# Sum tiles spread evenly between the w1 tiles of a transformer block's gated stage

**Profiler page.** One profiled execution on the slowest core, in us unless ns is written; L12 is line 12 of the kernel. 1 busy time (PEld: TensorE's weight loads), 2 busy tenths in 40 slices (PEclk: granted clock), 3 DMA queues, 4 the chain that ended last, 5 costly groups with the idle time before them and its releaser, 6 DMA issues.

```text
span 1339.9 us, 18596 instructions; the slowest of 8 cores (1333.4 to 1339.9 us)
## 1 busy us (share of the span) xinstructions
PE 1272.4 (95%) x6824; PEld 616.3 (46%) x6824; DVE 832.1 (62%) x1200; ACT 458.5 (34%) x562; POOL 80.9 (6%) x150
## 2 busy tenths in 40 slices
PE   4999999999979889899999999999999999999996
PEld 1344556666655334344444444444444444444443
DVE  0222467777784436577766676766794388585864
ACT  0031478877887553633123232230100400000005
POOL 4000000000010000101000000000000010000000
PEclk9999999999999999899999999999999999999999
DMA  9999999999789998899867777675452964435326
GB/s 151 174 246 280 314 276 266 281 277 269 242 265 338 322 336 266 280 330 342 282 244 251 274 256 286 244 248 215 146 201 69 308 244 149 157 135 172 126 87 253
DMA packets 47761, 321.52 MB, mean 240 GB/s; under 512 B 5296, under 2 KB 5552, under 8 KB 11824
## 3 DMA queue, kind: packets, MB, share of 16 engines
q1 hardware_dynamic: 26640, 188.12, 42.2%
q0 software_dynamic: 21024, 132.13, 33.5%
HBM read 324.42 MB, written 16.78 MB: 255 GB/s over the span
## 4 chain that ended last, share of the span: by engine, by line
PE 84%; DMA 9%; DVE 3%; issue 2%; ACT 1%; POOL 1%; DVEq 0%; ACTq 0%; SPq 0%; POOLq 0%
PE ps L905 40%; PE ps L1102 22%; PE ps L413 7%; DMA ST<-w_sb 5%; PE ps L473 4%; PE ps L514 4%; DMA X<-xT 4%; PE ps L369 3%; PE ps L353 3%; PE ps L683 1%; DVE QNX L588 0%; DVE XR L536 0%; ACT PT L487 0%; DVE ACC L319 0%; ACT XB L666 0%
## 5 line engine op out<-in xcount | busy, mean ns | idle before, releaser
L905 PE MATMUL ps<-XT,QNL 128*128 128x512 bf16 x2048 | 442.4, 379 | 0.0
L905 PEld LDWEIGHTS ps<-XT,QNL 128*128 128x128 bf16 x2048 | 200.4, 98 | 241.4
L1102 PE MATMUL ps<-W2Q,G 128*128 128x512 bf16 x1376 | 297.5, 379 | 0.9 <-DVE G L928 0.6
L1102 PEld LDWEIGHTS ps<-W2Q,G 128*128 128x128 bf16 x1376 | 134.5, 98 | 163.7 <-issue 1.8
L487 ACT ACTIVATE PT<-ps 128x768 bf16<-128x768 f32 (+3 forms) x176 | 148.6, 867 | 79.1 <-PE ps L473 75.0
L588 DVE SCALAR_TENSOR_TENSOR QNL<-ST,SM,QNL 128x1024 bf16<-128x1024 f32 x128 | 164.4, 1285 | 13.7 <-DVE QNL L586 0.5
L918 ACT ACTIVATE SIL<-ps,SM 128x512 f32<-128x512 f32 x52 | 35.7, 687 | 297.0 <-PE ps L905 284.3
L316 ACT ACTIVATE ST<-ST 128x1024 f32<-128x1024 f32 (+1 forms) x79 | 108.1, 1369 | 69.7 <-DMA ST<-w_sb 69.5
L413 PE MATMUL ps<-X,WQ 128*128 128x512 bf16 x512 | 130.2, 379 | 0.8 <-DVE RCA L533 0.8
L588 DVE SCALAR_TENSOR_TENSOR W2Q<-W2F,SM,W2Q 128x1024 bf16<-128x1024 f32 x88 | 110.9, 1260 | 9.2
L905 PE MATMUL ps<-XT,QNE 128*128 128x512 bf16 x416 | 95.9, 391 | 13.0 <-DVE QNE L588 10.5
(11 more groups left out here) (73 smaller groups left out, 878.6 us busy)
## 6 DMA issues: line engine op xcount, KB each, us to landing
ST<-w_sb SPq DMA_DIRECT2D x167, 1024.0 KB, 11.0
W2F<-w_sb POOLq DMA_DIRECT2D x80, 1024.0 KB, 7.4
X<-xT POOLq DMA_DIRECT2D x16, 512.0 KB, 51.3
WQ<-wq_sb POOLq DMA_DIRECT2D x16, 512.0 KB, 12.1
XR<-xq POOLq DMA_DIRECT2D x8, 1024.0 KB, 35.8
x1spill<-XR POOLq DMA_DIRECT2D x8, 1024.0 KB, 24.8
out<-X SPq DMA_DIRECT2D x7, 1024.0 KB, 4.1
W2F<-w_sb POOLq DMA_DIRECT2D x8, 768.0 KB, 6.3
```

Source lines behind the costliest of these rows:

```text
L905: t = put("pe", lambda e, ec=ec: e.matmul(bank(b), qn(k)[:, ec * 128:(ec + 1) * 128], XT[:, ec * 1024 + hf * 512:ec * 1024 + (hf + 1) * 51 ...
L1102: return put("pe", lambda e: e.matmul(bank(t), G[hc][:, t * 128:(t + 1) * 128], W2Q[j % 5][:, hl * 512:(hl + 1) * 512], start=(hc == 0), s ...
```

**Starting point.**

| what | value |
|---|---|
| timed runs, us | 1335.76, 1499.0, 1522.67 (median 1499.0) |
| profiled execution, us | 1341.49 |
| its span on the slowest core, us (cores: 1333.4 to 1339.9) | 1339.9 |
| TensorE busy | 1272.4 us (95%) |
| VectorE busy | 832.1 us (62%) |
| ScalarE busy | 458.5 us (34%) |
| chain that ended last: share of TensorE / DMA / VectorE | 84% / 9% / 3% |
| TensorE waiting in L905 for VectorE's QNE and QNX tiles | 10.5 us and 4.5 us |

**Reference program.**

```python
def ternary_quant(w):
    s = jnp.mean(jnp.abs(w))
    q = jnp.clip(jnp.round(w / s), -1.0, 1.0) * s
    return w + jax.lax.stop_gradient(q - w)
...
h1 = jnp.einsum('bsd,hd->bsh', x, ternary_quant(w1))     # x: (4, 2048, 2048)
h3 = jnp.einsum('bsd,hd->bsh', x, ternary_quant(w3))     # hidden 5461
g = jax.nn.silu(h1) * h3
return jnp.einsum('bsh,dh->bsd', g, ternary_quant(w2))
```

**Modification.** Only the list `LATE` differs. Its sum stays 25. After w1 3 there are three sum tiles instead of four, after w1 4 to w1 14 one and two in turn instead of two (and one or none towards the end), after w1 15 one instead of none, and the five kept tiles after w1 16 as before.

```diff
         EARLY = [3, 2, 6]
-        LATE = [4, 2, 2, 2, 2, 2, 2, 2, 1, 1, 0, 0, 0, 5]
+        LATE = [3, 1, 2, 1, 2, 1, 2, 1, 2, 1, 2, 1, 1, 5]
```

**Estimate beforehand.** The prediction took the weight loads, not TensorE, to bound the w1 stage. Filling the hole starts w3 5 to 8 us earlier, less about 1 us for a slower clock: from 1335.8 to about 1330 us, range 1322 to 1339.

**Outcome.** The kernel now needs 0.5% less time.

| | before | after |
|---|---|---|
| timed, median of 5 runs, us | 1335.76 | 1328.04 |
| ratio | 1 | 0.995 (95% interval 0.9932 to 0.9968) |
| span of the profiled execution's slowest core, us | 1339.9 | 1325.7 |
| TensorE busy, us | 1272.4 | 1266.3 |
| instructions | 18596 | 18596 |

The ratio compares undisturbed runs alone, so the median of 1499.0 us that the first three runs before gave plays no part. The change is worth about 6.6 us, half a per cent.

What follows compares the result with a forecast made beforehand.

Steps and rivals of the forecast that it cites:

- The predicted time: Whole kernel: about 1330 us, counted from 1335.8, range 1322 to 1339; chance 0.96 of staying within 2%.
- An earlier end of TensorE's waits alone gives nothing.: w1 stage: time saved per tile on TensorE comes back as idle time before w3.
- The weight loads set the pace, not TensorE: w1 stage: DMA is full at 338 GB/s up to 520 us; the win is the hole in the load stream.
- The hole's size and cause: Loads, 520 to 540 us: about 7 us lost, from w1 tiles rushing late and the last single sum behind SiLU evacuations.
- TensorE stays close behind the loads with 2.5 tiles for each w1 tile: w1 stage: 2.5 tiles load in about 7.8 us against TensorE's 6.9, so ScalarE isn't held up and the queue stays full.
- About 1 us for a slower clock after the longer idle stretch: TensorE at w3: about 1 us taken off the 5 to 8 us by which w3 starts earlier.
- The gain reaches the end: From w3 on: TensorE runs without gaps, so w3's earlier start shortens the whole kernel.

**Why the size was right and the reason only half of it.**

In this stage TensorE multiplies the w1 tiles, while the sum tiles of w3 come through the same load queue between them and ScalarE sums them; w3 can be used only when all of it is summed.

The main cause, stated outright: before the change two chains ended the w1 stage at the same moment, 140.0 and 140.2 us after its first unit. One was TensorE, held up by 12.0 us of waits for w1 tiles that came behind two sum tiles each (three loads at 338 GB/s take 9.3 us, the matmuls of one w1 tile 6.9 us). The other was the load queue, which stood still for a while because its last single sum tile was summed late. The even spread cures both: TensorE is done at 126.1 us, the last sum at 132.3 us, and w3 starts 7.8 us earlier (means over the 8 cores of one profiled execution of each kernel). The timed runs gave 0.995 of before (0.9932 to 0.9968), about 6.6 us.

- *The predicted time.* 1330 us was forecast and 1328.04 us measured. The forecast start of w3, 5 to 8 us earlier, held too: 7.8 us between the two profiled executions.
- *"An earlier end of TensorE's waits alone gives nothing."* Right. With the even queue kept and the hole put back by a later sum, TensorE finished w1 at 127.0 us after its first unit, the last sum ended only at 140.2 us, and the kernel took 1.0005 of before (0.9996 to 1.0014).
- *"The weight loads set the pace, not TensorE", so that filling the hole is the gain.* This is the step that failed. With only the late sum moved forward in the kernel before, the load stream was full again (327 GB/s in the slice from 520 to 530 us instead of 144) and the last sum ended 6.6 us earlier, but the kernel took 0.9983 of before (0.9973 to 0.9994). TensorE finished w1 only at 138.7 us after its first unit and waited for the sum on no core. The trace before showed it already: the matmul that needs the sum had waited only 1.70 us on the slowest core, and on three cores not at all. A chain that is cut can win only what the next one leaves, here about 2 us, not the 7 us of the hole. The prediction came out right because the same edit also shortened the second chain, by 13.9 us. The forecast gave that chain no share in the gain, so to this extent the number was luck.
- *The hole's size and cause.* The size is right: the 7 us worked out from the missing bandwidth come near the 6.6 us by which the last sum moved when the late sum alone was cured. Of the two causes that the prediction named, the rush of w1 tiles at the end of the queue and the last single sum behind SiLU evacuations, the second alone makes the hole: with that sum moved forward the rush stayed and the stream was full. The sum came late because ScalarE's sums run one tile behind the queue: the tile behind w1 12 stood in the step of w1 16, behind the evacuations of four steps.
- *TensorE stays close behind the loads with 2.5 tiles for each w1 tile.* Right, and better than that: with one load less ahead of w1 4 it began with a lead and ran eight tiles without a wait. That lead alone, with the rest of the queue as before, gave 0.9993 (0.9983 to 1.0003), so it does not carry the result.
- *About 1 us for a slower clock after the longer idle stretch.* Of the right kind, and if anything somewhat smaller. TensorE idled 4.3 us ahead of w3 before and 10.4 us after, and the first w3 tile then took 8.3 and 8.9 us to the start of the second, against 6.9 us at the full clock (means of 8 cores). From the start of w3 to the end it was 787.4 us before and 787.7 us after. The kernel with one sum tile less ahead of w1 4, which idled 4.2 us, also took 787.7 us, so these 0.4 us are not clear of the difference between executions.
- *The gain reaches the end.* Right, but for those 0.4 us.

**What to carry to other kernels.**

When a stage ends where two chains meet, read how long the engine at the meeting point waited there: 1.70 us of wait says that curing the other chain's 7 us hole is worth about that much (0.17% was measured, some 2 us), unless the engine's own chain is shortened as well. Look at that on every core, since the chain that comes last can differ between them. In a strictly ordered load queue with few slots, each consumer that frees a slot should keep the queue's own order and not stand behind work that waits for another engine: one sum taken three steps earlier in ScalarE's program brought the last sum 6.6 us forward, and one put behind three others set it back by 7.9 us.

**What was not expected of the hardware.**

The way back to the full clock ahead of w3 cost little more after a much longer idle stretch. TensorE idled, but for the small matmul of the w3 sum, 4.3 us from the end of w1 16 to the start of w3 before the change, 10.4 us after it and 17.4 us with the hole put back. The first w3 tile then took 8.3, 8.9 and 9.1 us to the start of the second, against 6.9 us at the full clock (all means of 8 cores). Single cores of one execution lie further apart than these means: 7.2 to 9.3 us before, 8.4 to 9.5 us after. On the slowest core after the change the granted clock was 0.50, the lower of its two levels (1.2 of 2.4 GHz), in the windows from 532.5 to 540 us, and 1.00 again from 542.5 us on. On two cores of the kernel before, which idled 3.2 us, it did not fall at all, and the first tile took 7.2 us.
